# Decoder layer on 8 cores: GpSimd forms the remainders of masked queries and keys from fp32 copies of ScalarE, with new orders and banks

### What is the reference?

```python
x = x + attn(layernorm(x), W_attn, b_attn, W_proj, b_proj, bias_table)   # causal, relative bias, 16 heads of 16
x = x + xattn(layernorm(x), ctx, ctx, mask, Wq, Wk, Wv, Wo)              # masked cross-attention, 16 heads
x = x + ffn(layernorm(x), w_gate, w_up, w_down)                          # 704 wide, operands rounded to fp4

# attention                                  # ffn
scores = q @ k.T / sqrt(16) + bias_or_mask   h = silu(fp4(x) @ fp4(w_gate).T) * (fp4(x) @ fp4(w_up).T)
probs  = softmax(scores)                     out = fp4(h) @ fp4(w_down).T
y      = (probs @ v) @ W_o                   # fp4: blocks of 16, scaled by max|x| / 6
```

### What was edited?

The function `rest_q` of DVE and its steps `L_q`, `B_q`, `L_k`, `B_k` are gone. After the leading parts ACT writes the same bank again, in fp32, to new tiles `qs` (two masks) and `ks`, and that copy frees the bank. POOL subtracts the leading part from the fp32 copy and writes the remainder. There is one `qs` and one `ks` for each attention, so ACT waits for POOL's remainder of the sequence before. The transposed scores wait for POOL's semaphores. The step lists of PE, ACT, DVE and POOL and the bank list `USES` are new throughout; `SCORES` is as it was.

```diff
+        qs = {s: sb(f"qs_{s}", [P, 2, 2 * P]) for s in "LB"}
+        ks = {s: sb(f"ks_{s}", [P, 2 * P]) for s in "LB"}
@@ POOL
+            def low_queries(b, s):
+                pool.wait_ge(sem(f"work{work_of(b, (s, 'q'))}_free"), work_used(b, (s, "q")) + 1)
+                pool.wait_ge(sem(f"{s}_q_hi"), 2 * (b + 1))
+                for e in range(2):
+                    nc.gpsimd.tensor_tensor(qm[OF[s]][b % 2][:, e, 1].rearrange("p c t -> p (c t)"), qs[s][:, e, :],
+                                            qm[OF[s]][b % 2][:, e, 0].rearrange("p c t -> p (c t)"), ALU.subtract)\
+                        .then_inc(sem(f"{s}_q_lo"), 1)
+            def low_keys(b, s):
+                pool.wait_ge(sem(f"work{work_of(b, (s, 'k'))}_free"), work_used(b, (s, "k")) + 1)
+                pool.wait_ge(sem(f"{s}_k_hi"), b + 1)
+                nc.gpsimd.tensor_tensor(khl[OF[s]][b % 2][:, 1].rearrange("p c t -> p (c t)"), ks[s][:, :],
+                                        khl[OF[s]][b % 2][:, 0].rearrange("p c t -> p (c t)"), ALU.subtract)\
+                    .then_inc(sem(f"{s}_k_lo"), 1)
@@ ACT
+            def whole_k(b, s):
+                n = work_of(b, (s, "k"))
+                if b:
+                    act.wait_ge(sem(f"{s}_k_lo"), b)
+                nc.scalar.activation(ks[s][:, :], work[n][:, 0:2 * P], ACT.Copy, scale=1.0 / WS).then_inc(sem(f"work{n}_free"), 1)
@@ ACT take_q, behind the two leading parts
+                if b:
+                    act.wait_ge(sem(f"{s}_q_lo"), 2 * b)
+                for e in range(2):
+                    last = nc.scalar.activation(qs[s][:, e, :], work[n][:, 0:2 * P], ACT.Copy, scale=qscale[:, e:e + 1])
+                last.then_inc(sem(f"work{n}_free"), 1)
@@ ACT L_k (B_k alike)
                 take(b, ("L", "k"), khl["A"][b % 2][:, 0], 1.0 / WS)
+                whole_k(b, "L")
@@ DVE
-            def rest_q(b, s):
-                n = work_of(b, (s, "q"))
-                dve.wait_ge(sem("qscale"), 1)
-                dve.wait_ge(sem(f"{s}_q_hi"), 2 * (b + 1))
-                for e in range(2):
-                    last = nc.vector.scalar_tensor_tensor(qm[OF[s]][b % 2][:, e, 1].rearrange("p c t -> p (c t)"), work[n][:, 0:2 * P],
-                                                          qscale[:, e:e + 1], qm[OF[s]][b % 2][:, e, 0].rearrange("p c t -> p (c t)"),
-                                                          ALU.mult, ALU.subtract)
-                last.then_inc(sem(f"work{n}_free"), 1)
-            def L_k(b):
-                rest(b, ("L", "k"), lambda x: khl["A"][b % 2][:, x], 1.0 / WS)
@@ PE transposed_scores
                     if qp:
-                        taken(b, ({"A": "L", "B": "B"}[s], "q"))
+                        pe.wait_ge(sem({"A": "L_q_lo", "B": "B_q_lo"}[s]), 2 * (b + 1))
                     if kp:
-                        taken(b, ({"A": "L", "B": "B"}[s], "k"))
+                        pe.wait_ge(sem({"A": "L_k_lo", "B": "B_k_lo"}[s]), b + 1)
```

More of the change, by code:

```diff
@@ L484, in rsqrt_L, with low_q_L, low_q_B, low_k_L @@
                 rsqrt_of_variance("L", b)
+            def low_queries(b, s):
[5 more added lines that the diff above has]
+                        .then_inc(sem(f"{s}_q_lo"), 1)
+            def low_q_L(b):
+                low_queries(b, "L")
+            def low_q_B(b):
+                low_queries(b, "B")
+            def low_keys(b, s):
[4 more added lines that the diff above has]
+                    .then_inc(sem(f"{s}_k_lo"), 1)
+            def low_k_L(b):
+                low_keys(b, "L")
+            def low_k_B(b):
+                low_keys(b, "B")
             def low_A(b):
@@ L509, in _ @@
             weight_remainder(2)
+            low_k_L(0)
+            low_q_L(0)
+            weight_remainder(3)
+            low_k_L(1)
             rsqrt_L(2)
-            weight_remainder(3)
-            vaug_once(1)
+            rsqrt_L(3)
             round_batch(GATE, 1)
-            rsqrt_L(3)
+            low_q_L(1)
             weight_remainder(4)
             low_A(0)
+            low_k_B(0)
+            low_k_L(2)
+            nmA(0)
+            low_q_L(2)
+            round_batch(UP, 0)
             weight_remainder(5)
-            nmA(0)
             rsqrt_A(0)
             rsqrt_L(4)
-            round_batch(UP, 0)
             low_A(1)
             round_batch(UP, 1)
+            low_q_B(0)
             round_batch(UP, 2)
@@ L526, in _ @@
             round_batch(TAILS, 0)
+            rsqrt_L(5)
+            low_A(2)
+            rsqrt_A(1)
+            low_k_L(3)
             round_batch(TAILS, 1)
-            low_A(2)
+            low_q_L(3)
             round_batch(TAILS, 2)
-            rsqrt_A(1)
             round_batch(DOWN, 0)
+            low_C(0)
             round_batch(DOWN, 1)
-            rsqrt_L(5)
-            low_C(0)
+            nmC(0)
+            low_q_B(1)
+            low_k_B(1)
+            round_x(0, 0)
@@ L535, in _ @@
+            round_batch(DOWN, 2)
             nmA(2)
-            round_batch(DOWN, 2)
-            nmC(0)
+            round_x(0, 1)
+            rsqrt_C(0)
+            scale_x(0)
             rsqrt_A(2)
[L539 to L542, removed]
+            low_q_L(4)
+            low_k_L(4)
+            round_x(0, 2)
             low_A(3)
-            round_x(0, 2)
+            low_k_B(2)
+            nmA(3)
+            low_C(1)
+            nmC(1)
@@ L560, in _ @@
+            rsqrt_L(7)
             rsqrt_A(4)
             low_C(2)
-            rsqrt_L(7)
+            low_q_B(3)
             nmC(2)
+            low_q_L(6)
+            low_k_B(4)
+            round_x(2, 0)
+            round_x(2, 1)
             rsqrt_C(2)
+            low_q_B(4)
+            scale_x(2)
+            round_x(2, 2)
+            low_k_L(6)
             round_h(1, 0)
-            scale_x(2)
-            round_x(2, 0)
             round_h(1, 1)
-            round_x(2, 1)
-            round_x(2, 2)
@@ L571, in _ @@
             low_A(5)
+            low_q_L(7)
+            low_C(3)
+            nmA(5)
             round_h(1, 2)
-            nmA(5)
-            low_C(3)
+            nmC(3)
             rsqrt_A(5)
+            round_x(3, 0)
+            rsqrt_C(3)
+            scale_x(3)
             round_h(2, 0)
-            nmC(3)
             round_h(2, 1)
-            rsqrt_C(3)
             round_h(2, 2)
+            round_x(3, 1)
+            low_k_L(7)
+            round_x(3, 2)
             low_C(4)
-            round_x(3, 0)
@@ L583, in _ @@
-            scale_x(3)
-            round_x(3, 1)
-            round_x(3, 2)
+            low_q_B(5)
+            low_A(6)
             nmC(4)
-            low_A(6)
+            rsqrt_C(4)
+            nmA(6)
+            scale_x(4)
             round_x(4, 0)
-            nmA(6)
-            rsqrt_C(4)
+            low_k_B(5)
             rsqrt_A(6)
-            scale_x(4)
             round_x(4, 1)
             round_x(4, 2)
+            low_k_B(6)
             low_A(7)
             nmA(7)
+            low_q_B(6)
@@ L597, in _ @@
+            rsqrt_A(7)
             round_h(3, 0)
-            rsqrt_A(7)
+            low_C(5)
             round_h(3, 1)
-            low_C(5)
+            nmC(5)
             round_h(3, 2)
-            nmC(5)
+            round_x(5, 0)
             rsqrt_C(5)
-            round_x(5, 0)
             scale_x(5)
             round_x(5, 1)
+            low_k_B(7)
             round_x(5, 2)
+            low_q_B(7)
             round_h(4, 0)
+            low_C(6)
             round_h(4, 1)
-            low_C(6)
+            nmC(6)
@@ L915, in _ @@
             exps_A(2, 2)
+            L_v(2)
             A_attT(1)
-            L_q(3)
[L918 to L922, removed]
+            exps_A(2, 3)
+            normalise_A(0)
+            L_k(3)
+            B_v(0)
+            B_yT(0)
+            magnitude_batch(TAILS)
+            B_q(0)
+            L_v(3)
+            A_attT(2)
+            take_piece(1)
+            normalise_L(4)
+            A_ctxT(1)
+            L_q(3)
             B_mT(0)
+            sqA(1)
             exps_B(0, 0)
             exps_B(0, 1)
+            B_k(1)
             exps_B(0, 2)
-            take_piece(1)
-            sqA(1)
-            L_k(3)
             exps_B(0, 3)
-            B_k(1)
-            A_attT(2)
+            L_xnT(4)
+            take_piece(2)
             magnitude_batch(DOWN)
-            L_v(3)
             normalise_A(1)
             L_mT(3)
-            take_piece(2)
+            B_v(1)
+            normalise_L(5)
+            B_yT(1)
+            A_ctxT(2)
+            take_piece(3)
+            C_attT(0)
             exps_A(3, 0)
-            B_yT(1)
             exps_A(3, 1)
             exps_A(3, 2)
-            take_piece(3)
+            exps_A(3, 3)
+            L_xnT(5)
             B_q(1)
-            exps_A(3, 3)
             L_k(4)
-            A_ctxT(2)
-            B_v(1)
-            C_attT(0)
+            L_q(4)
+            L_v(4)
+            centre_x(0)
```

(355 more changed lines are left out.)

348 lines of the change are left out of this document (139 added, 209 removed), and 30 rows, old and new, of the table USES.

### What did one profiled run look like?

The page is one execution under the profiler, slowest core; times in us unless marked ns, Lnnn a source line. Parts: engine busy times, 40 slices in busy tenths (PEclk is TensorE's granted clock), DMA queues, the critical chain, the costliest instruction groups (busy, mean ns, idle before and its releaser), DMA issues.

```text
span 240.6 us, 8213 instructions; the slowest of 8 cores (238.6 to 240.6 us)
## 1 busy us (share of the span) xinstructions
PE 219.7 (91%) x3370; PEld 156.9 (65%) x3370; DVE 210.4 (87%) x409; ACT 152.2 (63%) x348; POOL 122.1 (51%) x196
## 2 busy tenths in 40 slices
PE   0469899989999999999999999999999989999974
PEld 0357566665777775774787766778575756678662
DVE  1797999999989898998899967887999997998794
ACT  3965998683988847585659358746366675554240
POOL 4741654589589352239233911472616576473700
PEclk9999999999999999999999999999999999999999
DMA  4799920000000000000000000000000000000002
GB/s 98 214 230 288 316 71 3 1 3 3 3 3 0 3 3 4 4 3 0 3 25 3 3 0 4 3 25 23 3 3 1 3 4 3 0 25 0 23 0 68
DMA packets 8635, 8.83 MB, mean 37 GB/s; under 512 B 979, under 2 KB 7700, under 8 KB 8598
## 3 DMA queue, kind: packets, MB, share of 16 engines
q1 hardware_dynamic: 8598, 8.30, 12.1%
HBM read 7.25 MB, written 1.05 MB: 35 GB/s over the span
## 4 chain that ended last, share of the span: by engine, by line
PE 53%; DVE 29%; ACT 10%; issue 5%; DMA 1%; POOL 0%; SPq 0%; ACTq 0%; DVEq 0%; POOLq 0%
PE work L1816 8%; PE work L1709 5%; PE work L1838 4%; PE work L1733 4%; PE score L1757 3%; DVE negmax_B L1266 3%; PE score L1796 3%; PE work L1690 2%; PE score L1775 2%; DVE rsum_A L1273 2%; PE score L1776 2%; PE work L1714 2%; PE work L1842 2%; ACT probs L735 2%; PE work L1862 2%
## 5 line engine op out<-in xcount | busy, mean ns | idle before, releaser
L735 ACT ACTIVATE probs<-score 128x512 f32<-128x512 f32 x64 | 35.3, 603 | 10.5 <-PE score L1796 10.2
L424 POOL TENSOR_TENSOR mlp<-mlp 128x704 f32<-128x704 f32 x7 | 11.8, 1679 | 20.2 <-ACT mlp L674 20.2
L1266 DVE TENSOR_REDUCE negmax_A<-score 128x8 bf16<-128x1024 f32 x16 | 19.1, 1217 | 1.7 <-PE score L1766 1.7
L1838 PE MATMUL work<-wgu,xqT 128*128 128x512 f16 (+1 forms) x84 | 20.1, 362 | 0.3 <-DVE wd L1224 0.3
L1816 PE MATMUL work<-probs,ones_pad 128*32 128x128 f32 x512 | 19.9, 273 | 0.0
L1266 DVE TENSOR_REDUCE negmax_B<-score 128x8 bf16<-128x1024 f32 x16 | 19.1, 1216 | 0.0
L1816 PEld LDWEIGHTS work<-probs,ones_pad 128*32 128x32 f32 x512 | 14.7, 110 | 0.0
L1273 DVE RECIPROCAL rsum_B<-work 128x256 f32<-128x256 f32 x8 | 14.0, 1752 | 0.3 <-PE work L1816 0.3
L1273 DVE RECIPROCAL rsum_A<-work 128x256 f32<-128x256 f32 x8 | 14.0, 1750 | 0.0
L693 ACT ACTIVATE hqT<-work 128x512 f16<-128x512 f32 (+1 forms) x16 | 7.9, 492 | 8.5 <-PE work L1848 8.4
L1862 PE MATMUL work<-wd,hqT 128*128 128x256 f16 x96 | 12.0, 273 | 1.4 <-ACT hqT L693 1.4
(11 more groups left out here) (248 smaller groups left out, 686.0 us busy)
## 6 DMA issues: line engine op xcount, KB each, us to landing
out<-outt SPq DMA_DIRECT2D x8, 128.0 KB, 1.7
ctxt<-ctx SPq DMA_DIRECT2D x1, 896.0 KB, 13.1
xt<-x SPq DMA_DIRECT2D x1, 768.0 KB, 8.5
mlp<-w_down SPq DMA_DIRECT2D x1, 704.0 KB, 9.3
mlp<-w_gate SPq DMA_DIRECT2D x1, 640.0 KB, 8.1
mlp<-w_up SPq DMA_DIRECT2D x1, 640.0 KB, 9.6
raw_qk_A<-wqk_a SPq DMA_DIRECT2D x1, 512.0 KB, 4.3
raw_qk_B<-wqk_b SPq DMA_DIRECT2D x1, 512.0 KB, 9.7
```

What stands on the lines that cost most here:

```text
L424: nc.gpsimd.tensor_tensor(y, y, c, ALU.add).then_inc(sem(f"{name}_up"), 1)
L735: nc.scalar.activation(probs[:, k % SLOTS, :], score[p], ACT.Exp).then_inc(sem("probs"), 1)
L1266: nc.vector.tensor_reduce(negmax[OF[s]][b % 2][:, 2 * pair:2 * pair + 2, 0:HB], two.rearrange("p (b h t) -> p b h t", b=2, h=HB), AX_X, AL ...
L1838: nc.tensor.matmul(out2, xqT[b % 2][:, 0, k, :], wgu[:, wx, k, :, c0:c1], start=(k + wx == 0), stop=False)
```

### What were the times without the change?

| | before |
|---|---|
| time, median of 3 runs | 242.98 us (242.72 to 242.99) |
| the profiled execution, its own time | 242.4 us |
| its span, slowest core (all cores 238.6 to 240.6) | 240.6 us |
| PE busy | 219.7 us, 91% |
| DVE busy | 210.4 us, 87% |
| ACT busy | 152.2 us, 63% |
| POOL busy | 122.1 us, 51% |
| granted TensorE clock, by core | 0.997 to 1.0 |

### What was expected?

The prediction took TensorE and VectorE together to bound the kernel. From 243.0 us it subtracted 4 us for VectorE work off the path and added 1 us for less early slack: 240.0 us, range 235.5 to 245.0 us.

### Faster or slower?

New time over old: 0.9825, so faster.

| | before | after |
|---|---|---|
| time, median | 242.99 us (242.72 to 243.59) | 238.77 us (238.58 to 238.86) |
| ratio to before | 1 | 0.9825, 95% interval 0.980 to 0.985 |
| profiled execution, its own time | 242.4 us | 238.86 us |
| its span, slowest core | 240.6 us | 237.0 us (all cores 232.8 to 237.0) |
| DVE, ACT, POOL busy, us | 210.4, 152.2, 122.1 | 194.8, 167.0, 156.6 |

The kernel became faster by 4.2 us. One further execution of it was disturbed and took 271.69 us; the range and the ratio leave it out.

A forecast was written before the change was run, and what follows sets the result against it.

The forecast's parts named there:

- 29% of the chain on VectorE makes an even share of its work worth 6.4 us, and 4 us of it stays.: VectorE work on the path: even share of 22 us is 6.4 us, about 4 us kept as TensorE has little room.
- almost always busy from 30 to 200 us: From 30 to 200 us TensorE and VectorE both almost always busy; VectorE 28.73 of 30 us from 167 to 197 us.
- Banks of queries and keys come free without VectorE's queue.: Work banks of queries and keys: freed without waiting in VectorE's queue, a further gain given no size of its own.
- 22 us off VectorE, 22 us onto ScalarE, 34 us onto GpSimd.: Query and key remainders: VectorE loses 48 operations, 22 us; ScalarE gains 48 copies, 22 us; GpSimd 48 subtractions, 34 us.
- 1 us for less slack early.: From 30 to 90 us: about 8 us more on ScalarE, 12 on GpSimd, and a longer remainder path cost 1 us.
- The rival: Early half: ScalarE becomes the holding engine, half its added 8 us shows, about 245 us; no own chance, slower overall 0.33.
- The tail has no queries or keys and stays.: Tail of the kernel: contains no queries or keys, so its time stays unchanged.

The follow-up runs named there:

- the move alone: Kernel before with its orders and banks kept, query and key remainders moved to GpSimd with ScalarE's fp32 copies: 258.1 us, ratio 1.061.
- the orders alone: Changed kernel's orders and banks, but VectorE forms the remainders from the bank; no fp32 copies or GpSimd remainders: 256.1 us, ratio 1.054 to the kernel before.

### Why was the prediction right, and where its reason failed?

The forecast was 240.0 us, within 235.5 to 245.0, and faster with a chance of 0.62. The kernel takes 238.77 us against 242.99 us. Direction and range hold, and the gain of 4.2 us is larger than the 3.0 us forecast. The main step under it did not hold, so that the sum came out near the measured time is in part luck.

**The main cause.** The gain needs both halves of the change: work taken off VectorE, and orders and banks laid for a VectorE that is less loaded. With the old orders kept and VectorE's remainders cut to one column from the third sequence on, VectorE was busy 8.4 us less and the kernel took 243.09 us, no gain; with these remainders left out and the bank freed by ScalarE it was busy 11.8 us less and the kernel took 243.35 us. With the new orders and the move kept and 48 reciprocals that no other engine waits for put on VectorE, it was busy 11 us more (206.0 against 194.8) and the kernel took 243.26 us, the gain gone. Only new orders with a relieved VectorE give 238.8 us.

From the first exponential to the end the kernel took 210.2 us before and 205.4 us after. Of that gain 3.4 us lie before the start of the last four exponentials. What shrinks there is the time for which TensorE is held between matmuls (each start over 170 ns later than the usual spacing): 12.9 us before, 12.6 us with the remainders cut on the old orders, 9.3 us in the changed kernel, and 14.3 us with the reciprocals. By the semaphore updates VectorE ended 2.2, 1.6, 0.9 and 5.2 us of these holds. The other 1.4 us belong to the orders: from the start of the last four exponentials to the end it took 39.1 to 39.4 us in every run with the new orders, whatever VectorE's load, and 40.5 to 41.4 us in every run with the old ones.

**"29% of the chain on VectorE makes an even share of its work worth 6.4 us, and 4 us of it stays."** This is the step that failed. A share of the chain is what one path took, not what shortening it returns. When the remainders were cut on the old orders, VectorE's share fell to 11%, TensorE's rose to 70%, and the time stayed at 243.09 us. TensorE's own path through the old order was just as long. The 4 us had been a discount for TensorE's lack of room, but under the old orders there was no room at all. Nor was VectorE almost always busy from 30 to 200 us, as the prediction read: from 90 to 180 us it was busy for 79.2 of 90 us. The prediction treated the new orders as a detail and gave them no term; they are the condition of the gain.

**"Banks of queries and keys come free without VectorE's queue."** True of the program, but worth nothing on the old orders: with ScalarE freeing them right after the leading part the kernel took 243.35 us. On the new orders it counts. With VectorE's remainders back in its queue, cut short, it was busy for 203.4 us and the kernel took 250.4 us; with idle reciprocals at exactly the same places of its queue it was busy for 206.0 us and the kernel took 243.26 us. In the first TensorE waited up to 2.5 us for a key remainder in VectorE's queue, in the second for none. So I read the 7 us as the cost of these waits; ScalarE and GpSimd also had more work in the second, which makes it no faster. I had chosen those places, so the size holds for them alone.

**"22 us off VectorE, 22 us onto ScalarE, 34 us onto GpSimd."** GpSimd's busy time rose by 34.5 us, as priced (671 ns a query remainder for the 707 ns assumed). The other two sums were too large: VectorE fell by 15.6 us and ScalarE rose by 14.8 us. The mean durations were right, but consecutive operations overlap. A pair of query remainders of 477 ns each is shown as 0.87 us from start to end, and on the chain it takes 0.78 us. So count times mean duration overstates what an engine is given. The Trainium skill says the same in "Perfetto Trace Analysis", section "Optimizing Scalar/DVE Operations": of an instruction's profiled latency, the half that is the acknowledgement of the write overlaps the next instruction. The overlap in this trace agrees in direction.

**"1 us for less slack early."** With most of the fp32 copies and GpSimd's remainders left out of the changed kernel it took 237.75 us, so the new work on both engines costs about 1 us in all, at the edge of what the intervals resolve. From 30 to 90 us ScalarE was busy for 51.6 and GpSimd for 50.7 of 60 us, close to the 53 and 51 us that the prediction implied. The rival, ScalarE as the engine that holds the early half at 245 us, did not come true: its share of the chain went from 10% to 8%.

**"The tail has no queries or keys and stays."** Counted from the start of the last four exponentials it went from 40.5 to 39.1 us. All runs with the new orders have 39.1 to 39.4 us there and all with the old ones 40.5 to 41.4 us, so it follows from the orders, to which the prediction gave no term. Which of the moved steps does it stays open.

**What stays open.** How much the move alone or the orders alone could reach with step places as well tuned as those of the two kernels. My placements took 258.1 and 256.1 us. With the load cut from the third sequence on they took 251.9 and 250.4 us, so more than half of that loss is something else, by my reading the places. Open too is how the time falls with VectorE's load between the busy times that were run: 198.6, 202.0 and 210.4 us on the old orders, 194.8 and 206.0 us on the new ones.

### What carries over to other kernels?

When two engines each have almost no room, the chain of waits can name one of two paths of equal length. Here relief of its engine bought nothing until the orders were laid anew. Test this before building the move: leave the work out (cut to one column, waits kept) on the old orders, and put an equal idle load back on the new ones; the two runs together tell relief from order. Price in-order queues by their places, not only by their sums: two insertions into tuned lists, each at the time at which the inputs were there, lost 7 to 9 us that stayed when most of their load was cut.

### What did the hardware show that I had not expected?

A VectorE operation with two SBUF inputs can stand still for as long as a GpSimd operation runs. The added operation that read a constant and a spare tile in SBUF had 470 ns as its shortest and 3020 ns as its longest time. The lines of DVE and of POOL for the same microseconds (start, duration), and before them the group (minimum, median, maximum in ns):

```profile
L1242 DVE SCALAR_TENSOR_TENSOR pad_out<-ident,qscale,pad_hi x48: 470/756/3020, 21.7 to 216.2; 128x256 f16<-128x256 f32 x48
```

```profile
151.47 1.59 DVE L1242 SCALAR_TENSOR_TENSOR pad_out<-ident,qscale,pad_hi 128x256 f16<-128x256 f32 x1
```

```profile
151.09 1.69 POOL L428 TENSOR_TENSOR mlp<-mlp 128x704 f32<-128x704 f32 x1
```

DVE's operation began inside POOL's, which ended at 152.78 us, and ended 0.28 us behind it. The remainder that it stood for, with one input in PSUM, took 467 to 485 ns in the kernel before, and the reciprocals with a single SBUF input took 321 to 355 ns beside the same GpSimd work. The Trainium skill states this in "SBUF — State Buffer", section "SBUF: two separate sides": a VectorE operation with two SBUF inputs and a GpSimd operation that reads SBUF exclude each other for the whole instruction. The trace agrees: the operation above took 1.59 us beside GpSimd's and 0.47 us at its shortest.

The changed kernel itself has such meetings. In the clearest (VectorE's lines first, then GpSimd's):

```profile
41.66 1.23 DVE L1357 SCALAR_TENSOR_TENSOR raw_v_A<-maskt,seenm 128x1024 bf16<-128x1024 f32 x1
42.80 1.96 DVE L1295 TENSOR_TENSOR mlp<-mlp,wscale 128x1280 f32<-128x1280 f32 x1
```

```profile
42.12 1.28 POOL L507 TENSOR_TENSOR khl_A<-ks_L,khl_A 128x256 f16<-128x256 f32 x1 [0.81 <-ACT ks_L L764]
```

The key remainder began inside VectorE's mask operation and took 1.28 us, where the seven others of its group took 0.66 to 0.83 us. VectorE's weight operation began inside that remainder and took 1.96 us, where it took 1.48 us before. It also accounts for about two thirds of why these key remainders took 785 ns in the mean and the query remainders of the same shape 671 ns; what lengthened the others I did not test. VectorE's row maxima, whose input is in PSUM, took 1216 ns before and 1219 ns after.

A stall of TensorE costs more than its length. In the run with the new orders alone, TensorE was busy 1.77 of the 4 us from 44 to 48 us, its granted clock was 0.64 in that stretch and 0.50 in the next 4 us, which is 1.2 instead of 2.4 GHz, and full again from 52 us on. Of the same value products, one group of 16 began 0.86 us after the one before it at 0.50, and 0.43 us after it at the full clock (start and duration, the two pairs):

```profile
48.85 1.08 PE L1816 MATMUL work<-probs,vpad_A 128*32 128x128 f32 x16
49.71 1.08 PE L1816 MATMUL work<-probs,ones_pad 128*32 128x128 f32 x16
```

```profile
74.83 0.62 PE L1816 MATMUL work<-probs,ones_pad 128*32 128x128 f32 x16
75.26 0.62 PE L1816 MATMUL work<-probs,vpad_B 128*32 128x128 f32 x16
```
